# Layer 0 of a two-layer graph attention kernel: new mask codes, the complement made by a shift, one plain-mask chunk, three VectorE tiles, and the next head's product on GpSimd

### Which function is being tuned?

```python
h = jnp.maximum(_layernorm(x), 0.0)                  # x: 2048 x 512, adj: 2048 x 2048
seq = (h @ W_seq).reshape(N, H, DH)                  # H = 16, DH = 32
score1 = jnp.einsum('nhd,d->hn', seq, a1)
score2 = jnp.einsum('nhd,d->hn', seq, a2)
scores = leaky_relu(score1[:, :, None] + score2[:, None, :], 0.2)
attn = jax.nn.softmax(scores + (1.0 - adj) * -65500.0, axis=-1)
hidden = jnp.einsum('hij,jhd->ihd', attn, seq).reshape(N, 512) @ W_out + b_out
x = x + jax.nn.elu(hidden)
```

### What was edited?

In layer 0 a set mask byte is now 192 instead of 56. ScalarE compares by a scaled copy that saturates at the ends of int8 instead of a sign, and VectorE's compare gives 127 or 128; ANDed with the mask, one of the two codes is left. The complement u is made from the ANDed word by a shift to the right by one and an AND with a constant, in place of an XOR with the mask. One chunk is a plain-mask chunk instead of three, and there the mask goes with the negated values. VectorE compares three tiles a head instead of two, ScalarE 13 instead of 14. From head 2 on the f32 product of the next head's values is done by GpSimd, in two pieces, and starts when the second chunk's u of the current head is written; VectorE keeps the two subtractions. In the first transform VectorE sets the lowest bit of the scores in eight small operations, so that no sum is zero. The bias of layer 0's output is loaded at the end of layer 0 and not at its start. Layer 1 keeps its sign and XOR.

```diff
+BIG = 2.0 ** 60
 S2 = 16
...
     PAIRS = H // 2
     bd, ratio, neg_s2, sh, zr, lift, inv_n, shift, one_minus_e = small
-    act_tiles = [jt for jt in range(NT) if jt not in dve_tiles]
-    NA, ND = len(act_tiles), len(dve_tiles)
...
+    def compared_before(tiles, m, b, half):
+
+        n = [UNITS * len(own) for own in tiles]
+        return (n[0] + n[1]) * m + n[0] * b + len(tiles[b]) * half
+
+    def weighted_before(h):
+
+        if isinstance(h, int) and h == 1 or mean is not None:
+            return WEIGHT_STEPS * (h + PIECES - 1)
+        return WEIGHT_STEPS * (PIECES - 1) + (WEIGHT_STEPS - 1) * h + 1
...
+    def value_parts(b, tiles):
+
+        return parts[:, b, 0:2 * NT, :, :].rearrange("p (x t) c d -> p x t c d", x=2)[:, :, tiles, :, :]
+
+    def product(engine, h, b, tiles):
+
+        n = tiles.stop - tiles.start
+        src = v[:, tiles, h * D1:(h + 1) * D1] if isinstance(h, int) else v[:, :, bass.ds(h * D1, D1)]
+        f = bd[:, :, tiles, h:h + 1] if isinstance(h, int) else bd[:, :, :, bass.ds(h, 1)]
+        return engine.tensor_tensor(value_parts(b, tiles)[:, :, :, 0, :], src.unsqueeze(1).to_broadcast([P, 2, n, D1]),
+                                    f.to_broadcast([P, 2, n, D1]), ALU.mult)
...
+            else:
+                for h in range(2, H):
+
+                    pool.wait_ge(u_ready, NU * (h - 1) + u_chunks.index(1) + 1)
+                    pool.wait_ge(chunk_done, (NC - 1) * h)
+                    product(nc.gpsimd, h, h % 2, slice(0, NT - CH)).then_inc(multiplied, 1)
+                    pool.wait_ge(group_done, NG * h)
+                    product(nc.gpsimd, h, h % 2, slice(NT - CH, NT)).then_inc(multiplied, 1)
...
+                    if mean is None:
+                        act.activation(shift[:, 0, b, :].unsqueeze(2), neg_s2[:, :, hs], ACT.Copy, scale=-BIG,
+                                       bias=1024.0).then_inc(act_shift, 1)
...
-                                       ACT.Sign, bias=shift[:, 0, b, jt:jt + 1], scale=-1.0
+                                       ACT.Sign if mean is not None else ACT.Identity, bias=shift[:, 0, b, jt:jt + 1],
+                                       scale=-1.0 if mean is not None else BIG
...
                 if c == 0:
-                    return nc.vector.tensor_tensor(w[:, :, :, 0, :], src.unsqueeze(1).to_broadcast([P, 2, n, D1]),
-                                                   f.to_broadcast([P, 2, n, D1]), ALU.mult)
+                    return product(nc.vector, 2 * m + b, b, tiles)
+                w = value_parts(b, tiles)
...
@@ -253,16 +287,24 @@
 
 
                 h = 2 * m + b
+                done = weighted_before(h)
+                by_pool = mean is None and not (isinstance(h, int) and h == 1)
+                if by_pool:
+                    done = done - 1
                 for c in steps:
+                    if c == 0 and by_pool:
+                        continue
                     if c < 3:
-                        if c:
-                            dve.wait_ge(weighted, WEIGHT_STEPS * (h + PIECES - 1) + c)
+                        if c == 1 and by_pool:
+                            dve.wait_ge(multiplied, 2 * h - 2)
+                        elif c:
+                            dve.wait_ge(weighted, done + c)
                         weigh(m, b, c).then_inc(weighted, 1)
                     else:
                         if MT:
-                            dve.wait_ge(weighted, WEIGHT_STEPS * (h + PIECES - 1) + 3)
+                            dve.wait_ge(weighted, done + 3)
                             negate(b, 0, MT // CH).then_inc(weighted, 1)
-                        dve.wait_ge(weighted, WEIGHT_STEPS * (h + PIECES))
+                        dve.wait_ge(weighted, done + WEIGHT_STEPS)
                         dve.sem_inc(parts_ready, 1)
 
             def split_first(n):
...
-                if UNITS == 1 and c < NC - 1 and any(jt // CH == c for jt in dve_tiles):
+                if UNITS == 1 and c < NC - 1 and any(jt // CH == c for jt in dve_tiles[b]):
...
+                            how = (127.0, ALU.is_le, ALU.add) if mean is None else (float(TWO8), ALU.is_gt, ALU.mult)
                             nc.vector.tensor_scalar(t_buf[:, half, jt, :], s1[:, b, half * QN:(half + 1) * QN],
-                                                    shift[:, 1, b, jt:jt + 1], float(ONE8), ALU.is_gt,
-                                                    ALU.mult).then_inc(done, 1)
+                                                    shift[:, 1, b, jt:jt + 1], *how).then_inc(done, 1)
...
-                nc.vector.tensor_tensor(words(u_buf[:, half, at:at + CH, :]), words(t_buf[:, half, jts, :]),
-                                        words(mask[:, jts, half * QN:(half + 1) * QN]),
-                                        ALU.bitwise_xor).then_inc(u_ready, 1)
+                if mean is None:
+                    nc.vector.tensor_scalar(words(u_buf[:, half, at:at + CH, :]), words(t_buf[:, half, jts, :]), 1, 0x4040,
+                                            ALU.logical_shift_right, ALU.bitwise_and).then_inc(u_ready, 1)
+                else:
+                    nc.vector.tensor_tensor(words(u_buf[:, half, at:at + CH, :]), words(t_buf[:, half, jts, :]),
+                                            words(mask[:, jts, half * QN:(half + 1) * QN]),
+                                            ALU.bitwise_xor).then_inc(u_ready, 1)
...
-                                    others = mask[:, jt, query].bitcast(fp8)
+                                    others, other_values = mask[:, jt, query].bitcast(fp8), minus
                                     others = u_buf[:, half, own_rank(jt, u_chunks), rows(it)].bitcast(fp8)
+                                    other_values = NT + jt
                                 last = nc.tensor.matmul(psum[:, it * TW + W3:it * TW + 2 * W3], others,
-                                                        moving(b, slice(NT + jt, NT + jt + 1)),
+                                                        moving(b, slice(other_values, other_values + 1)),
                                                         start=False, stop=(jt == NT - 1 and last_in_bank))
...
-            nc.gpsimd.tensor_copy(one_hot[:, :], ident[:, 0:1]).then_inc(const, 1)
+            nc.gpsimd.tensor_scalar(one_hot[:, :], ident[:, 0:1], -0.5, None, ALU.mult).then_inc(const, 1)
+            nc.gpsimd.memset(most[:, :], float(TWO8)).then_inc(const, 1)
...
                 act.activation(mask[:, 4 * q:4 * q + 4, block_of(b)], adj[:, u % 4, :, :], ACT.Copy,
-                               scale=float(ONE8)).then_inc(masked, 1)
+                               scale=float(TWO8)).then_inc(masked, 1)
...
-                act.activation(e_row[:, block_of(b)].bitcast(fp8), ps[:, 6, :], ACT.Relu, bias=1.0,
-                               scale=-1.0, saturate=False).then_inc(e_ready, 1)
+                act.wait_ge(const, 7)
+                act.activation(e_row[:, block_of(b)], ps[:, 6, :], ACT.Relu, bias=most[:, :],
+                               scale=float(TWO8) / 2.0).then_inc(e_ready, 1)
...
+            def part_scores(n):
+
+
+
+                dve.wait_ge(s_out, GROUP * n + GROUP)
+                low_half = words(sc[:, GROUP * n:GROUP * n + GROUP, :])[:, :, 0::2]
+                nc.vector.tensor_scalar(low_half[:, :, 0:S2], low_half[:, :, 0:S2], 0xFFFE, None,
+                                        ALU.bitwise_and).then_inc(parted, 1)
+                nc.vector.tensor_scalar(low_half[:, :, S2:SC], low_half[:, :, S2:SC], 1, None,
+                                        ALU.bitwise_or).then_inc(parted, 1)
...
+                if s >= 5 and s % 4 == 1:
+                    part_scores(s // 4 - 1)
...
+            part_scores(3)
             join(3)
...
             def turn_rows(n):
-                pe.wait_ge(s_out, GROUP * n + GROUP)
+                pe.wait_ge(parted, 2 * n + 2)
...
-                            one_hot=own("one_hot", [P, 1], bf16), half=half[:, 0:1], **transform_parts(own))
+                            one_hot=own("one_hot", [P, 1], bf16), most=own("most", [P, 1]), half=half[:, 0:1], **transform_parts(own))
...
-            out_w, out_b = own("out_w", [P, KT, F]), own("out_b", [P, F])
+            out_w, out_b = own("out_w", [P, KT, F]), s1[:, 1, 0:F]
             prefetch = [(out_w[:, :, :], w_out.rearrange("(k p) n -> p k n", p=P)),
-                        (out_b[:, :], b_out.partition_broadcast(P)),
...
-            attend(0, "a0", 16, 32, 1, (0, 2, 4), (7, 15), (1, 3), v0, prefetch=prefetch)
+            attend(0, "a0", 16, 32, 1, (0,), ((3, 7, 15), (3, 7, 15)), (1, 5), v0, prefetch=prefetch,
+                   prefetch_late=[(out_b, b_out.partition_broadcast(P))])
```

More of the change, by code:

```diff
@@ L24 @@
 ONE8 = 56
+TWO8 = 192
+BIG = 2.0 ** 60
 S2 = 16
@@ L69, in attention @@
     bd, ratio, neg_s2, sh, zr, lift, inv_n, shift, one_minus_e = small
-    act_tiles = [jt for jt in range(NT) if jt not in dve_tiles]
```

(34 more changed lines are left out.)

### What does the profiler show before the change?

One profiled execution on the slowest core, in us unless ns is written; L12 is line 12 of the kernel. 1 busy time (PEld: TensorE's weight loads), 2 busy tenths in 40 slices (PEclk: granted clock), 3 DMA queues, 4 the chain that ended last, 5 costly groups with the idle time before them and its releaser, 6 DMA issues. The chain is left out here.

```text
span 1142.3 us, 31886 instructions
## 1 busy us (share of the span) xinstructions
PE 1094.0 (96%) x14072; PEld 1063.9 (93%) x14072; DVE 971.1 (85%) x1082; ACT 839.5 (73%) x754; POOL 41.2 (4%) x65
## 2 busy tenths in 40 slices
PE   7998899999999999999889989999999999999797
PEld 7988899999999999999779989999999999999786
DVE  4769999999999999999487758898988988986666
ACT  4877999999999999994233337966967869664453
POOL 1100000000000000000012230000000000000000
PEclk8998999999999999999899999999999999999999
DMA  9934111011111101100022211000101001010412
GB/s 350 333 130 165 39 39 39 39 39 39 39 39 39 39 40 39 39 39 3 20 93 75 74 38 40 38 2 38 39 1 38 13 26 38 1 38 20 148 46 102
DMA packets 21566, 70.17 MB, mean 61 GB/s; under 512 B 2880, under 2 KB 3264, under 8 KB 16448
## 3 DMA queue, kind: packets, MB, share of 16 engines
q1 hardware_dynamic: 21440, 68.23, 16.7%
HBM read 59.64 MB, written 8.59 MB: 60 GB/s over the span
## 5 line engine op out<-in xcount | busy, mean ns | idle before, releaser
L539 PE MATMUL ps<-a0parts,a0t_buf 128*128 128x99 bf16 (+1 forms) x4096 | 448.9, 224 | 6.9 <-DVE sums L351 5.6
L209 ACT ACTIVATE a0t_buf<-s,a0shift 128x2048 int8<-128x2048 f32 x222 | 422.9, 1989 | 10.9 <-PE ps L540 8.7
L539 PEld LDWEIGHTS ps<-a0parts,a0t_buf 128*128 128x128 fp8e4 x4096 | 383.2, 96 | 9.1 <-issue 8.7
L539 PE MATMUL ps<-a1parts,a1t_buf 128*128 128x195 bf16 x2048 | 362.0, 250 | 3.0 <-issue 3.0
L540 PE MATMUL ps<-a1parts,a1u_buf 128*128 128x195 bf16 x2048 | 362.0, 249 | 0.0
L209 ACT ACTIVATE a1t_buf<-s,a1shift 128x1024 int8<-128x1024 f32 x253 | 264.7, 1134 | 1.3 <-ACT a1shift L195 1.2
L540 PE MATMUL ps<-a0parts,a0u_buf 128*128 128x99 bf16 x2560 | 241.3, 207 | 0.0
L540 PEld LDWEIGHTS ps<-a0parts,a0u_buf 128*128 128x128 fp8e4 x2560 | 235.8, 96 | 0.0
L540 PE MATMUL ps<-a0parts,mask 128*128 128x99 bf16 x1536 | 214.9, 208 | 0.0
L539 PEld LDWEIGHTS ps<-a1parts,a1t_buf 128*128 128x128 fp8e4 x2048 | 197.0, 96 | 3.4 <-issue 3.4
L540 PEld LDWEIGHTS ps<-a1parts,a1u_buf 128*128 128x128 fp8e4 x2048 | 196.8, 96 | 0.0
(11 more groups left out here) (179 smaller groups left out, 1308.9 us busy)
## 6 DMA issues: line engine op xcount, KB each, us to landing
s<-s_rows SPq DMA_DIRECT2D x22, 1024.0 KB, 4.8
t_adj<-in_adj_t SPq DMA_DIRECT2D x16, 1024.0 KB, 7.6
t_xs<-in_x SPq DMA_DIRECT2D x16, 256.0 KB, 5.2
m_xs<-in_x SPq DMA_DIRECT2D x16, 256.0 KB, 2.7
x<-m_xs SPq DMA_DIRECT2D x16, 256.0 KB, 2.0
mask<-x SPq DMA_DIRECT2D x4, 1024.0 KB, 9.1
out<-mask SPq DMA_DIRECT2D x8, 512.0 KB, 2.8
t_wt<-in_wt_seq SPq DMA_DIRECT2D x1, 1024.0 KB, 6.8
```

What stands on the lines that cost most here:

```text
L209: act.activation(t_buf[:, half, jt, :].bitcast(i8), s1[:, b, half * QN:(half + 1) * QN], ACT.Sign, bias=shift[:, 0, b, jt:jt + 1], scale=- ...
L539: nc.tensor.matmul(out_t, t_tile, t_values, start=(jt == 0 and first_in_bank), stop=False)
```

### How fast was the old version?

| what | value |
|---|---|
| median of 3 runs | 1145.3 us (1143.46 to 1146.16) |
| the profiled execution | 1144.11 us, span 1142.3 us |
| TensorE matmul, busy | 1094.0 us, 96% |
| VectorE, busy | 971.1 us, 85% |
| ScalarE, busy | 839.5 us, 73% |
| GpSimd, busy | 41.2 us, 4% |

### What happened to the run time?

Run time went down by 2.9%.

The kernel takes 1114.0 us (median, 1111.3 to 1115.4) against 1145.7 us before in the same comparison: a ratio of 0.971, 95% interval 0.969 to 0.974, so 31.7 us less. The profiled execution took 1111.26 us, its span is 1109.5 us against 1142.3 us.

The account below looks back on a forecast made before the run. VectorE was taken to bound layer 0's head, TensorE close behind: 1.6 us less a head over 15 repetitions gives 24 us, perhaps 1 us is taken back, so 1122 us, range 1109 to 1138.

Parts of the forecast that it names:

- 15 repetitions give 24 us: Layer 0: the saving of 1.6 us a head, over 15 repetitions, was forecast to give 24 us.
- VectorE sets the new period: Layer 0 head: TensorE and ScalarE finish earlier than VectorE, so VectorE's 27.0 us should be the new period.
- The shift was priced at 0.7 us: VectorE's complement in layer 0: seven one-source shifts at some 0.7 us, 4.9 us instead of 6.1 us for five XORs.
- a shift no faster than the XOR: Strongest rival, in VectorE's complement: seven shifts cost 8.5 us, VectorE grows 2.0 us a head, kernel 1176 us; slower overall 0.09.
- GpSimd's product hides: Values' f32 product in layer 0: GpSimd has some 10 us until VectorE needs it, so it was expected to hide.
- The sum of -1.6 us a head: VectorE's work per layer 0 head: product -1.22, third compare +1.28, negated copies -0.46, complement -1.2, together -1.6 us.
- VectorE's queue almost without a gap: Layer 0 steady state before the change: VectorE's queue runs almost without a gap and sets the period, TensorE close behind.
- the old period: One layer 0 head before the change: 28.60 us, taken as the distance between two drains of the sums.
- Little of the other savings is seen: Layer 0: ScalarE's lost compare (1.9 us) and TensorE's 64 single-width matmuls a head should show little, VectorE being last.
- both engines busy for 27.95 of 28.60 us: Layer 0 head before: TensorE and VectorE each busy 27.95 us, ScalarE 26.70 us, so no engine can give much alone.
- About 1 us for the first transform and the bias: Outside layer 0's heads: eight small VectorE operations in the first transform and the later bias load cost perhaps 1 us.

### Why was the prediction right in direction, and too small in layer 0?

The forecast was 1122 us (1109 to 1138): VectorE, said to set the period of a head, loses 1.6 us, 15 repetitions give 24 us, about 1 us is paid elsewhere. The kernel takes 1114.0 us after 1145.7 us. In the traces two misses of opposite sign partly cancel: layer 0 gave 38.1 us where 24 were forecast, and what lies around it took 5.3 us where 1 was forecast, 1.75 us of them a chance of when the first mask copy starts.

**The main cause.** The gain is layer 0's: a head takes 25.86 us where it took 28.36 us, because VectorE, which sets that period, has 2.50 us less of work and waiting and the two engines close behind it were relieved as well. Before the change three engines needed almost the same time for a head: VectorE 28.36 us with its waits, TensorE 27.81 us, ScalarE 26.93 us. The change shortens all three, VectorE to 25.86, ScalarE to 25.03 us and TensorE by about 2.9 us, since 64 matmuls of 91 ns from start to start became matmuls of 46 ns. So the period could fall by 2.50 us. Each part taken back alone shows that engine as the limit at once: with the three plain-mask chunks TensorE is busy for 200.0 of 200 us, the head takes 27.81 us and the kernel 1145.4 us, as long as before; with 14 compares on ScalarE the period is 26.92 us and the kernel takes 1129.5 us; with the XOR VectorE needs 29.47 us and the kernel takes 1168.4 us, slower than before.

**VectorE sets the new period: right.** Busy time from 200 to 400 us and VectorE's waits from 180 to 490 us in the changed kernel:

```profile
200.00:400.00 200.00, 194.12 (x3950) 193.12 (x3948) 197.25 (x235) 198.49 (x113) 17.34 (x16) 1.00 0.13 45
...
DVE a0t_buf L368 <- issue: 0.9, 5, 0.2
```

ScalarE is as busy as VectorE there (198.5 and 197.3 of 200 us), but it needs only 25.03 us a head and runs ahead into free places of the code buffer; VectorE never waits for its codes in that stretch. And with the product put back on VectorE (both kernels with VectorE waiting for its own negation again, see below) 1.17 us of work lengthen the head by 1.12 us and the kernel by 14.9 us, from 1121.1 to 1136.0.

**The shift was priced at 0.7 us by the halving seen between f32 operations with one and with two sources: right.** It takes 690 ns against 1222 ns for the XOR. The forecast for a shift no faster than the XOR was 1176 us; with the XOR itself put back the kernel took 1168.4 us. The Trainium skill, page "VectorE: DVE Perf Modes", section "Side-by-side: where the cycles go for N=2048 bf16", gives about 693 ns for 2048 bf16 elements at four a cycle and 1224 ns at two; this trace agrees with both on 16-bit integers, 690 ns for the shift with an AND and 1222 ns for the XOR.

**GpSimd's product hides: right.** Its two pieces, 1.79 and 0.42 us a head, lie under drains that stay at 0.97 us each. The Trainium skill, page "GPSIMD Engine Reference", section "1. Specifications", says that GpSimd shares SBUF interfaces with VectorE and is in contention with instructions in a two-port mode or with two SBUF inputs. The drains read one source, from PSUM, and they did not get longer; a product placed under other VectorE instructions was not tried.

**The sum of -1.6 us a head was mis-sized: 2.50 us were measured.** The largest missing term is a wait. In the kernel before, VectorE waits for the end of its own negation before it declares the next head's values ready, and the trace shows 0.63 us of idle time a head there. The prediction called VectorE's queue almost without a gap and left it out. In the changed kernel the count waited for is one step lower, the gap shrinks to 0.08 us, and raising the count again makes the head 0.63 us and the kernel 7.0 us longer (1121.1 us). Only the declaration comes earlier: by the code the next AND, which TensorE also awaits, stands behind the negation in VectorE's queue. The Trainium skill, page "VectorE: DVE Perf Modes", section "The DRAIN you can't avoid", reports that eight copies took as long with a semaphore after each as with one after the last. The run with the raised count does not contradict that: its semaphore instruction starts 0.04 us after the end of the negation. What costs is what stands behind the wait at the turn from one head to the next: register instructions, the loop's branch and further waits take 0.82 us there, and with the lower count most of them run before or under the negation. The rest of the difference is 0.25 us at the complement and 0.1 us at the negation; smaller ones cancel. Distances from start to start, not durations, are what adds up on a full queue (a XOR of 1.22 us takes 1.14, a shift of 0.69 takes 0.61). And the old period was read from one head of an alternating pair, 28.60 us for a mean of 28.36.

**"Little of the other savings is seen" misled.** It is true of the kernel after, where VectorE is last. But the forecast saving of VectorE, 1.6 us, was three times the 0.55 us by which TensorE stood under the old period. TensorE's share was a condition of the gain, and the sign of it was there: both engines busy for 27.95 of 28.60 us in the kernel before.

**About 1 us for the first transform and the bias: too small.** The transform got 3.3 us longer. The eight operations on the scores take 0.2 us each, but TensorE's transposes now wait for VectorE's queue, 2.7 us in four waits; before three of the four the scores had been copied 3.6 us before VectorE came to its operation on them. Without the eight operations the stretch is 3.2 us shorter again. The later bias load shows no cost: 0.3 us differ behind the start of the next stage, less than the 2.5 us by which seven traces with the late load differ among themselves there.

Together: 14 periods between the first and the last drains give 34.4 us, the last head 2.9 us and the first 0.8 us, 38.1 us in layer 0; 5.0 us go in front of it, of which 3.3 us are the transform's.

### What carries over to other kernels?

Where two engines are each busy for 98% of a stage, price what the second one needs alone before a saving on the first is counted: here 3 us less work on VectorE shortened the head by 0.55 us until TensorE's 2.9 us went too. On an engine whose queue is full, add distances from start to start over a whole loop pass, and look for the idle time behind a wait on the engine's own last result: here such a wait in front of a loop's branch left 0.8 us of branch and register instructions uncovered. A small operation put between two engines costs the waiting engine the queue in front of it and not only its own 0.2 us: here 0.7 us at a transpose.

### What did the runs show of the hardware that was not expected?

VectorE's wait for its own 0.26 us negation left it idle for 0.86 and 0.51 us in alternate heads, and for 0.17 us or nothing where the wait was already met. With three plain-mask chunks and the wait already met a negation of 0.77 us left nothing either. The semaphore itself was seen 0.04 us after the negation's end; in the 0.86 us case the other 0.82 us are the branch, register instructions and further waits, which with the wait already met run while VectorE still works.
